# A two-layer relational graph convolution on one core: a fourth tile by TensorE in five laps of a layer, window starts loaded once a lap, and x's bias sums moved between the layers

**Profile.** How to read it: one execution, slowest core, us unless ns; L and a number is a source line. 1 busy time by engine, 2 the same in 40 slices (tenths; PEclk the granted TensorE clock), 3 DMA queues, 4 the chain that set the end, 5 groups by cost and what they waited for, 6 DMA issues and landing times.

```text
span 807.6 us, 22915 instructions
## 1 busy us (share of the span) xinstructions
PE 720.7 (89%) x5841; PEld 692.6 (86%) x5841; DVE 667.2 (83%) x1025; ACT 591.5 (73%) x1923; POOL 593.6 (74%) x631
## 2 busy tenths in 40 slices
PE   0489889999999999999979999999889989989896
PEld 0479888889999999999968999899889989989885
DVE  7868888889889889889548888888888888888881
ACT  8788676777877877878467777777777777777661
POOL 7777777677777777777747777777777777777773
PEclk9999999999999999999989999999999999999998
DMA  7422223223233223223222222222222222222221
GB/s 237 128 54 74 72 77 84 62 77 84 72 79 81 73 77 85 73 75 84 76 61 57 57 62 59 59 62 62 60 61 60 58 59 65 60 58 62 59 60 46
DMA packets 50810, 58.82 MB, mean 73 GB/s; under 512 B 14076, under 2 KB 39664, under 8 KB 50672
## 3 DMA queue, kind: packets, MB, share of 16 engines
q0 software_dynamic: 19968, 40.93, 19.8%
q1 hardware_dynamic: 28512, 15.60, 6.6%
q10 hardware_dynamic: 2192, 0.73, 0.4%
HBM read 46.08 MB, written 4.84 MB: 63 GB/s over the span
## 4 chain that ended last, share of the span: by engine, by line
PE 32%; issue 18%; DVE 16%; POOL 15%; SPq 6%; DMA 3%; ACT 3%; DVEq 3%; ACTq 2%; POOLq 0%
POOL gathered L401 15%; PE gather_ps L1021 13%; DVE source_onehot L746 10%; PE window_ps L976 8%; PE edge_ps L1021 5%; SPq L300 4%; DMA gathered<-rows,slot_index 3%; DVEq L717 2%; PE block_ps L1076 2%; DVE sums L728 2%; PE other_block_ps L1036 2%; SPq L303 1%; ACT select L520 1%; ACT select L512 1%; ACTq L300 1%
## 5 line engine op out<-in xcount | busy, mean ns | idle before, releaser
L401 POOL DMA_INDIRECT gathered<-rows,slot_index x608 | 575.2, 946 | 198.7 <-issue 172.3
L746 DVE TENSOR_TENSOR source_onehot<-other_block_ps,constants_sb 128x1664 fp32r<-128x1664 f32 (+1 forms) x276 | 497.5, 1817 | 38.3 <-PE other_block_ps L1036 22.4
L520 ACT ACTIVATE select<-select,weight,minus_weight 128x96 f32<-128x96 f32 x766 | 301.4, 457 | 86.0 <-issue 60.5
L1021 PE MATMUL gather_ps<-parts,source_onehot 128*128 128x256 f32 x2300 | 304.2, 285 | 8.6 <-DVE source_onehot L746 8.6
L1021 PEld LDWEIGHTS gather_ps<-parts,source_onehot 128*128 128x128 f32 x2300 | 278.9, 188 | 9.9 <-DVE source_onehot L746 9.9
L512 ACT ACTIVATE select<-constants_sb,key 128x96 f32<-128x96 f32 x766 | 226.5, 364 | 16.7 <-issue 16.7
L976 PE MATMUL window_ps<-select,gathered 128*128 128x96 f32 x1492 | 199.3, 276 | 20.0 <-DMA gathered<-rows,slot_index 13.7
L976 PEld LDWEIGHTS window_ps<-select,gathered 128*128 128x128 f32 x1492 | 184.6, 193 | 26.6 <-issue 12.1
L1021 PE MATMUL edge_ps<-parts,source_onehot 128*128 128x256 f32 x1150 | 157.2, 288 | 7.0 <-DVE parts L765 2.7
L1021 PEld LDWEIGHTS edge_ps<-parts,source_onehot 128*128 128x128 f32 x1150 | 142.1, 190 | 14.3 <-DVE source_onehot L746 10.3
L728 DVE TENSOR_TENSOR sums<-sums,window_ps 128x96 f32 x392 | 98.2, 251 | 63.0 <-DVE sums L728 31.3
(11 more groups left out here) (94 smaller groups left out, 231.2 us busy)
## 6 DMA issues: line engine op xcount, KB each, us to landing
rowwise_rows<-rows SPq DMA_DIRECT2D x1536, 0.5 KB
act_rows<-rows ACTq DMA_DIRECT2D x1024, 0.5 KB
gathered<-rows,slot_index POOLq DMA_INDIRECT x608, 2.6
sums<-zeros SPq DMA_DIRECT2D x24, 256.0 KB
x_sb<-x_blocks SPq DMA_DIRECT2D x5, 320.0 KB, 5.6
rows<-h_rows SPq DMA_DIRECT2D x5, 320.0 KB, 2.8
rows<-h_rows SPq DMA_DIRECT2D x24, 64.0 KB
out_rows<-h_rows SPq DMA_DIRECT2D x24, 64.0 KB
```

What stands on the lines that cost most here:

```text
L401: nc.gpsimd.indirect_dma_start(out=gathered[:, s, k, :], out_offset=None, in_=rows[l], in_offset=bass.IndirectOffsetOnAxis(ap=slot_index[: ...
L520: last = nc.scalar.activation(select[:, s, k, :], select[:, s, k, :], ACT.Relu, bias=weight[:, ds(g * GROUP + k, 1)], scale=minus_weight[: ...
L746: nc.vector.tensor_tensor(source_onehot[:, blocks, :], sources_ps[:, None, k * P:(k + 1) * P].to_broadcast([P, count, P]), node_id[:, bloc ...
L1021: last = nc.tensor.matmul(gather_ps[q // len(HALVES)][:, 0:PARTS * F], source_onehot[:, b, :], parts[l][:, b, :, :].rearrange("p q f -> p ...
```

**Old kernel.**

| what | value |
|---|---|
| time, median of 3 runs (lowest to highest) | 811.39 us (810.45 to 813.66) |
| the profiled execution: its own time / its span | 809.4 us / 807.6 us |
| busy: TensorE matmul, weight load | 720.7 us (89%), 692.6 us (86%) |
| busy: VectorE, ScalarE, GpSimd | 667.2 us (83%), 591.5 us (73%), 593.6 us (74%) |
| chain that ended last, by engine | PE 32%, issue 18%, DVE 16%, POOL 15%, SPq 6%, DMA 3%, ACT 3%, DVEq 3% |
| of it, VectorE's register loads (DVEq L717) | 2% |
| VectorE's joins (L757) | 138 in 38.6 + 19.1 us |
| VectorE's bias sums (L713) | 25 in 6.8 us |

**Reference program.**

```python
def rgcn_conv(x, src, dst, edge_type, edge_weight, W, root, bias):
    xj = x[src]
    m = zeros((50000, 128))
    for r in range(4):
        m = m + (edge_type == r)[:, None] * (xj @ W[r])
    m = m * edge_weight[:, None]
    return segment_sum(m, dst, 3125) + x @ root + bias

ew = (edge_weight - edge_weight.min()) / (edge_weight.max() - edge_weight.min() + 1e-8)
h = maximum(layernorm(x), 0)
h = relu(rgcn_conv(h, src, dst, edge_type, ew, W1, root1, b1))
out = x + rgcn_conv(h, src, dst, edge_type, ew, W2, root2, b2)
```

**Patch.** Five things change together. In laps 6, 10, 15, 19 and 22 of each layer TensorE also makes the last tile of slot 0's group, so that GpSimd gathers one tile less in each; the second layer gets a seventh row-wise lap, and the row-wise laps are 4, 7, 11, 14, 17, 21 (and 24 in the second layer). VectorE loads the first nodes of all the windows of a lap with one list of register loads, in place of four packed loads that it takes apart by division. ScalarE loads the starts of its row-wise fetches ahead of a group's wait, not between the selections. `x`'s bias is added in two instructions between the layers and not block by block in the first, and the regularity test moves to later laps. At the transition TensorE's idle transposes ahead of the second layer's first products go, with 12 new ones ahead of each layer's last window; the first two pieces are built behind the first layer's last adds; and `sums` is cleared for four blocks at a time, not for each. (The diff is cut; the branch for irregular edges, which these inputs don't take, is left out.)

```diff
+EXTRA_LAPS = (6, 10, 15, 19, 22)
...
-ROWWISE_LAPS = (4, 8, 12, 16, 20, 24)
-ROWWISE_PER_LAP = 32
+ROWWISE_LAPS = ((4, 7, 11, 14, 17, 21), (4, 7, 11, 14, 17, 21, 24))
+ROWWISE_PER_LAP = (36, 38)
+CLEARED_BLOCKS = 4
 ACT_ROW_LAPS = (8, 13, 18, 24)
 ACT_ROWS_FROM = 2
+ACT_ROWS_PER_GROUP = 6
...
-        source_cols = sb("source_cols", [P, len(MATMUL_SLOTS)])
+        source_cols = sb("source_cols", [P, SLOTS])
...
         def by_matmul(l, lap, s):
-            return s in MATMUL_SLOTS and matmul_lap(l, lap)
+            return s in MATMUL_SLOTS and matmul_lap(l, lap) or s == 0 and lap in EXTRA_LAPS
+
+        def slots_by_matmul(lap):
+            return range(SLOTS) if lap in EXTRA_LAPS else MATMUL_SLOTS
+
+        def first_piece(lap):
+
+            return -len(HALVES) if lap in EXTRA_LAPS else 0
+
+        def product_bank(s):
+
+            return MATMUL_SLOTS.index(s) if s in MATMUL_SLOTS else 1
 
         def piece_number(l, lap, q):
 
-            return (lap - MATMUL_FROM[l]) * PIECES + q
+            earlier = [PIECES - first_piece(before) for before in range(MATMUL_FROM[l], lap)]
+            return sum(earlier) + q - first_piece(lap)
 
         def matmul_number(l, lap, s):
 
-            return (lap - MATMUL_FROM[l]) * len(MATMUL_SLOTS) + MATMUL_SLOTS.index(s)
+            earlier = [len(slots_by_matmul(before)) for before in range(MATMUL_FROM[l], lap)]
+            return sum(earlier) + list(slots_by_matmul(lap)).index(s)
...
-        def rowwise_so_far(lap):
-            return sum(before <= lap for before in ROWWISE_LAPS + ACT_ROW_LAPS)
+        def rowwise_so_far(l, lap):
+            return sum(before <= lap for before in ROWWISE_LAPS[l] + ACT_ROW_LAPS + EXTRA_LAPS)
...
+                if fin is regular_finish[0] and (b + 1) % CLEARED_BLOCKS == 0:
+
+                    first = b + 1 - CLEARED_BLOCKS
+                    sp.dma_start(sums_of[:, :, first * P:(b + 1) * P],
+                                 zeros[:, None, 0:CLEARED_BLOCKS * P].to_broadcast([P, R, CLEARED_BLOCKS * P])
                                  ).then_inc(fin["sums_released"], 16)
...
-                    gather_rowwise(l, 0, 2 * ROWWISE_PER_LAP)
+                    gather_rowwise(l, 0, 2 * ROWWISE_PER_LAP[l])
                     for b in range(LAST):
-                        gather_rowwise(l, (b + 2) * ROWWISE_PER_LAP, ROWWISE_PER_LAP)
+                        gather_rowwise(l, (b + 2) * ROWWISE_PER_LAP[l], ROWWISE_PER_LAP[l])
...
+                flag = flag_value(sp) if fin is regular_finish[l] else None
                 sp.wait_ge(fin["stored"], 16 * BLOCKS)
+                return flag
...
+                flag = store(l, regular_finish[l])
+                with sp.If(flag != 0):
                     store(l, again_finish[l])
...
-                nc.scalar.copy(source_cols[:, :], tiles[:, MATMUL_SLOTS[0]:, GROUP - 1]
+                nc.scalar.copy(source_cols[:, :], tiles[:, :, GROUP - 1]
                                ).then_inc(cols_ready[l], 1)
 
-            fetched, starts = [0, 0], []
+            fetched, loaded, starts = [0, 0], [0, 0], []
+
+            def load_starts(l, lap):
+
+                if lap >= ACT_ROWS_FROM and loaded[l] < P * len(ACT_ROW_LAPS) and len(starts) < ACT_ROWS_PER_GROUP:
+                    starts.extend(row_starts(mybir.EngineType.Activation, act_row_index, loaded[l] // P, loaded[l] % P,
+                                             INDEX_RUN))
+                    loaded[l] += INDEX_RUN
...
-                    if not starts:
-                        starts.extend(row_starts(mybir.EngineType.Activation, act_row_index, i, p, INDEX_RUN))
                     fetch_row(act, l, starts.pop(0), act_rows, i % 2, p, act_rows_fetched[l][i])
...
             def replace_index(l, g, s):
 
+                load_starts(l, g // SLOTS)
                 act.wait_ge(windows_summed[l], g - SLOTS + 1)
                 place_index(l, g, s)
                 renew_select(l, g, s)
...
-                    place_cols(l, 0)
...
                     act.wait_ge(windows_summed[0], GROUPS)
+                    place_cols(1, 0)
                     for s in range(SLOTS):
                         place_index(1, s, s)
...
-                pair = base_sb[:, :].rearrange("p (g j) -> p g j", j=PER)
-                link(nc.vector.scalar_tensor_tensor(out=first_nodes[:, :], in0=pair[:, :, 1], scalar=float(NODE_UNIT),
-                                                    in1=pair[:, :, 0], op0=ALU.mult, op1=ALU.add))
...
             def edge_regularity(lap):
 
-                if lap == 3:
+                if lap == 8:
                     link(nc.vector.scalar_tensor_tensor(out=column[:, :], in0=dst_sb[:, :], scalar=float(R),
                                                         in1=type_sb[:, :], op0=ALU.mult, op1=ALU.add))
-                elif lap == 4:
+                elif lap == 10:
                     link(nc.vector.tensor_scalar(regular[:, :], inside[:, :], 0.0, None, ALU.is_ge))
-                elif lap == 5:
...
-            def bias_own_rows(b):
-
-                nc.vector.tensor_tensor(x_sb[:, b * F:(b + 1) * F], x_sb[:, b * F:(b + 1) * F], b_sb[1][:, :], ALU.add
-                                        ).then_inc(x_biased, 1)
-
-            def window_cols(g):
-                both = dve.value_load(first_nodes[0:1, ds(g, 1)], min_val=0, max_val=NODE_UNIT * N_NODES - 1)
-                return [both % NODE_UNIT, both // NODE_UNIT]
-
-            def add_window(l, g, s, j, cols):
+            def bias_own_rows(blocks):
+
+                own = x_sb[:, blocks.start * F:blocks.stop * F].rearrange("p (b f) -> p b f", f=F)
+                nc.vector.tensor_tensor(own, own, b_sb[1][:, None, :].to_broadcast([P, blocks.stop - blocks.start, F]),
+                                        ALU.add).then_inc(x_biased, 1)
+
+            def window_cols(lap):
+
+                windows = slice(lap * SLOTS * PER, min((lap + 1) * SLOTS, GROUPS) * PER)
+                _, firsts = nc.values_load_multi_w_load_instructions(
+                    base_sb[0:1, windows], engines=[mybir.EngineType.DVE], min_val=0, max_val=N_NODES - 1,
+                    skip_runtime_bounds_check_because="the first edge's destination node, a row of the result")
+                return list(firsts)
+
+            def add_window(l, g, s, j):
                 if j == 0:
 
                     dve.wait_ge(windows_summed[l], g + 1)
                 if not is_static(g) or g * PER + j > 0:
 
                     dve.wait_ge(window_added[l], g * PER + j)
-                its_sums = sums_of[:, :, ds(cols[j], NODES_IN_WINDOW)]
+                its_sums = sums_of[:, :, ds(firsts[g * PER + j - firsts_from[0]], NODES_IN_WINDOW)]
                 nc.vector.tensor_tensor(its_sums, its_sums, window_ps[s % 2][:, j * COLS:(j + 1) * COLS]
                                         .rearrange("p (r n) -> p r n", r=R), ALU.add).then_inc(window_added[l], 1)
 
-            def add_windows(l, g, s, cols):
+            def add_windows(l, g, s):
                 for j in range(PER):
-                    add_window(l, g, s, j, cols)
+                    add_window(l, g, s, j)
+
+            firsts, firsts_from = [], [0]
+
+            def next_firsts(lap):
+                firsts[:] = firsts[-2:] + window_cols(lap) if lap > 0 else window_cols(lap)
+                firsts_from[0] = lap * SLOTS * PER - (PER if lap > 0 else 0)
...
-                k, blocks = q // len(HALVES), HALVES[q % len(HALVES)]
-                if q == 0:
+                s, blocks = q // len(HALVES) + 1, HALVES[q % len(HALVES)]
+                if q == first_piece(lap):
 
                     dve.wait_ge(sources_spread[l], lap - MATMUL_FROM[l] + 1)
                 count = blocks.stop - blocks.start
                 nc.vector.tensor_tensor(source_onehot[:, blocks, :],
-                                        sources_ps[:, None, k * P:(k + 1) * P].to_broadcast([P, count, P]),
+                                        sources_ps[:, None, s * P:(s + 1) * P].to_broadcast([P, count, P]),
...
                 nc.vector.tensor_reduce(out=gathered[:, s, GROUP - 1, :],
-                                        in_=gather_ps[MATMUL_SLOTS.index(s)][:, 0:PARTS * F].rearrange("p (q f) -> p f q", f=F),
+                                        in_=gather_ps[product_bank(s)][:, 0:PARTS * F].rearrange("p (q f) -> p f q", f=F),
                                         axis=AX.X, op=ALU.add).then_inc(matmul_rows_ready[l], 1)
...
-                if MATMUL_FROM[l] == 0:
-                    for q in range(PIECES - 1):
+                    for q in range(len(HALVES), PIECES - 1):
+                        if q == len(HALVES):
+                            dve.wait_ge(params_loaded, 96)
+                            bias_own_rows(HALVES[0])
                         build_piece(l, 0, q)
-                if l == 1:
-
-                    dve.wait_ge(regular_finish[0]["sums_released"], 16 * LAST)
```

(159 more changed lines are left out.)

11 lines of the change are left out of this document (3 added, 8 removed).

**Outcome.** The kernel now needs 6.3% more time.

The changed kernel takes 862.88 us (860.04 to 864.43) against 810.92 us: by the means of the runs 1.063 times the time before, 95% interval 1.059 to 1.067. The prediction, 804 us in a range of 796 to 813, missed; so did its price for the other side, 826 us.

The account below looks back on a forecast made before the run. The prediction took GpSimd's gathers to bound both layers: 811.4 - 13.5 for fewer gathers + 6 for long laps + 1.5 for the clearing - 1.4 for a smaller lag = 804 us, range 796 to 813.

Parts of the forecast that it names:

- its price for the other side: Laps with an extra tile: paced by TensorE and not recovered, 1.5 us longer in each of ten, 826 us; slower with 0.16.
- a gain of 13.5 us: GpSimd, both layers: 11 gathers fewer, 5 in the first and 6 in the second, at 1.23 us each.
- Its price of a tile: Per extra tile: VectorE two one-hots of 1.82 us and a join of about 0.4, some 4 us; TensorE 3.3 us.
- its own price of 1.23 us a gather: GpSimd: gathers with their issue gaps, (575.2 + 172.3) / 608 = 1.23 us per gather.
- the term for long laps: Laps with an extra tile, both layers together: an estimated 6 us of the gain given back.
- the neighbours' idle time would absorb them: Long laps: four slots let GpSimd run some gathers ahead, so part of a long lap is absorbed; 6 us given back.
- GpSimd as the bound of both layers: Both layers: GpSimd's gathers and issue gaps take 748 us of a span of 807.6.
- TensorE's 97% of busy time: Steady stretches: TensorE busy 97% and 93%, VectorE 86% and 87%, called close to full.
- 1.5 had been guessed for the clearing of four blocks: Transition: GpSimd's wait ends behind a clearing transfer of four blocks instead of one; 1.5 us added as a guess.
- the 1.4 us that the forecast took off for this: Second layer: 1.4 us off for a smaller TensorE lag, its 5.33 us of fillers no longer run before the first products.

**Why the prediction was wrong.**

**The main cause was not in the sum.** The kernel became 52 us slower because SyncE became the engine that sets the pace, and the forecast did not price SyncE at all. It took 11 gathers off GpSimd, a gain of 13.5 us "if the others keep pace", and looked at TensorE, VectorE and ScalarE for that. It counted the tile that the seventh row-wise lap takes off GpSimd, and wrote nothing for the engine that has to fetch it, nor for the closer row-wise laps (every 3.4 laps and not every 4) with 36 and 38 rows a lap. With the old row-wise laps and 32 rows a lap put back, and all else as changed, the kernel took 814.83 us and not 862.88: that schedule costs 48.05 us. Without the extra tiles it costs as much, 855.19 against 807.46 us.

**The number was in the trace before.** Row fetches don't count as busy time, so SyncE has no line among the busy engines. But its timeline shows 32 rows in 11.8 to 12.1 us, one load of 16 row starts of 1.24 us among them, so about (12.1 - 1.24) / 32 = 0.34 us a row; and its waits show the room it had. In the second layer that was 1.9 us a lap. In the first, from 90 to 392 us, SyncE waited for no block at all, and 6.9 us in four waits for a buffer to come free:

```profile
SPq L303 <- PE window_ps L976: 6.9, 4, 2.0
```

In the second layer six rows more are 2.0 us into 1.9, and the longer loads come on top: SyncE's own work in a lap was on average 15.6 - 1.9 = 13.7 us and became 17.2 us, 3.5 more, of which the rows explain 2.0 and the loads 1.4. Over most of that layer SyncE then waited 0.8 us in all. TensorE stood 39.1 us before tiles that were not complete.

**The broken runs are more than half of it, and most of that in the second layer.** 36 and 38 are no multiples of the 16 row starts that one load fetches, and 38 is no multiple of four: a load that began off a multiple of four took up to 3.1 us for 14 starts, a whole one of 16 took 1.23. With leftover starts kept for the next lap (104 loads and not 139) the kernel took 835.01 us, 27.9 us less. From lap 4 to lap 24 of the second layer the changed kernel took 335.4 us, 313.3 us with whole runs, and 309.8 us with the old row fetches. Lap 4 of that layer came at 516.2 us in the changed kernel, at 511.9 with whole runs and at 493.4 with the old fetches: so 18.6 us of what the whole runs leave are lost in the first layer. There laps 7, 14 and 17 want their tile sooner than SyncE has issued its rows, and TensorE's waits stayed, 7.2 us at lap 7. From 34.5 us to lap 17 at 316 us SyncE's waits in that kernel were 0.2 us in all. It issued rows, loads and stores without a pause, and fewer rows a lap would only have put more stores ahead of the rows wanted. By this the first layer's loss lies in the closer laps and not in the number of rows a lap; that is argued from one trace, and the two were not tried apart.

**A wait costs more than its length.** After the wait of 6.86 us at lap 7 the changed kernel's TensorE ran at half its clock: the granted clock of the next stretch is 0.50, the lower of its two levels (1.2 and 2.4 GHz), and 25 products took 4.93 us, where 25 of them take 343.3 / 2550 x 25 = 3.4 us by the mean of the page after. The granted clock is the third number from the end of a row:

```profile
139.70:146.50 6.80, 0.02 (x1) 0.00 (x0) 0.70 (x3) 0.75 (x4) 2.75 (x3) 0.82 0.20 50
146.50:150.00 3.50, 3.42 (x16) 3.42 (x17) 0.53 (x3) 2.51 (x9) 1.34 (x2) 0.50 0.01 1
```

```profile
147.03 4.93 PE L1082 MATMUL gather_ps<-parts,source_onehot 128*128 128x256 f32 x25
```

The Trainium skill (TensorE: Matmul & The Clock Gate, What's actually happening) says that an idle array falls to 1.2 GHz; the trace agrees, with 0.50 after 6.8 us in which TensorE was busy 0.02 us. Over the span the clock fell from 0.990 to 0.964.

**The extra tiles: right engines, wrong sign.** The forecast gave them, with the seventh row-wise lap, a gain of 13.5 us on GpSimd and took 6 us back for long laps. Its price of a tile was about right (two one-hot pieces and a join on VectorE, some 4 us), but the ten tiles alone cost 7.4 us (814.83 against 807.46 us). By its own price of 1.23 us a gather ten gathers less are 12.3 us, so the term for long laps should have been 19.7 us and not 6. The step that failed is that the neighbours' idle time would absorb them. In the second layer ordinary laps ran in 14.3 to 14.7 us once GpSimd didn't hold them, but a lap with the extra tile took 18.5 to 19.2 us, 4 to 5 more: by the chain VectorE's 4 us join the loop of one-hots and products one after the other, for a gather of 1.23 us saved. From the row-wise lap 4 to lap 24 the second layer still gained (309.8 against 314.5 us); there GpSimd's gathers and issue had been 89% of the chain without extra tiles. The first lost more (322.2 against 310.5 us).

The forecast began with GpSimd as the bound of both layers, and for the first that was wrong. In the chain of the kernel before, GpSimd's gathers are 29.8% of 500 to 780 us, but 11.9% of 150 to 400 us, where TensorE's products come first (without the extra tiles, but with the rest of the change, they are 57.5% and 18.3%):

```profile
by line: PE gather_ps L1021 23.9%; issue 14.4%; PE window_ps L976 13.2%; POOL gathered L401 11.9%; DVE source_onehot L746 9.2%; PE edge_ps L1021 8.6%; PE block_ps L1076 4.6%; PE other_block_ps L1036 2.5%; DVEq L717 2.4%; PE block_ps L1056 2
```

TensorE's 97% of busy time in the first layer, which the forecast quoted, was the sign. Its price for the other side, a lap paced by TensorE, had this mechanism at 1.5 us for each of ten laps, 15 us; it was 7.4, and the other 48 came from the row-wise fetches.

**The transition: small, and half right.** GpSimd's first gather of the second layer came 4.1 us behind the issue of the last store before, and 6.3 us behind it after: 2.2 us more, where 1.5 had been guessed for the clearing of four blocks. In all five kernels with the new clearing it is 6.2 to 6.4 us; that the clearing does it was not tested by itself. The lag of TensorE shrank: its first products of the second layer start 2.0 us before GpSimd's first gather, where they started 6.8 us behind it (419.19 against 412.39 us). But the 1.4 us that the forecast took off for this had no row behind it, and no run shows it: with neither the new row schedule nor the extra tiles the way from lap 24 of the first layer to lap 4 of the second took 83.3 us, and 81.4 us before. As a whole the rest of the change, register loads and transition included, made the kernel 0.4% faster (807.46 us, 0.9958, interval 0.9941 to 0.9976).

**What to carry to other kernels.**

Where work moves off the engine that bounds, price it on the engine that receives it, and ask that engine's room in the trace: for a queue that only issues DMAs, that is its own waits per lap, as the page shows no busy time for it. TensorE and VectorE, 86 to 97% busy in their loop, had little room for a serial 4 us; look at the chain of each stage before naming one bound for all, since the same tile gained in the layer that GpSimd held and lost in the other, where TensorE and VectorE were already on the chain. When a count per lap is changed, see whether it is still a multiple of the runs in which its indices are loaded, and of four.

**What the runs showed of the hardware.**

SyncE's loads of row starts were fast in fours. Beginning at a multiple of four, 4 starts took 0.56 us and 16 took 1.23 us in the median; beginning off one, 6 starts took 1.5 us, 10 took 2.3 and 14 took 3.1 us, about 0.2 us for each start more. The kernel without extra tiles, which loads the same lengths, shows the same times. VectorE's loads of a single register took 0.30 us in the median (196 of them, in the kernel before). Issuing a row of 0.5 KB took 0.23 us by itself and about 0.34 us with what lies between two. After 6.8 us in which it was busy 0.02 us TensorE ran at a granted clock of 0.50, and 25 products took 4.93 us, where they take 3.4 us on average.
